# LSTM tiles run by quarters of 16 graphs, with the attention of finished quarters between later steps

## The diff under test

The steps of the LSTM are put in a fixed list of units by quarters of 16 graphs; a window-4 tile of one quarter runs beside window-2 tiles of the next. From the fourth unit on, all gates use the same four PSUM banks, and 46 attention slots (numbers -8 to 37) are spread over the steps by their columns; the other four banks hold the attention. Inside a step TensorE runs the parts of a slot between the products of the gates. From slot 40 on the attention uses all eight banks. The scores of a graph are two matmuls of 64 rows and 256 columns instead of one of 128 rows and 512 columns; the keys are copied once by ScalarE and spread by four DMAs. The copy of the values goes from VectorE to ScalarE, the rolled loops are written out, and several LSTM results reuse the gates' buffers.

```diff
+    units = [in_turn(tile_steps(2, 0, 0), tile_steps(2, 1, 1)), in_turn(tile_steps(3, 0, 0), tile_steps(3, 1, 1))]
+    for q in range(QUARTERS - 1):
+        units.append(in_turn(tile_steps(2, 2 * q + 2, 0) + tile_steps(2, 2 * q + 3, 0), tile_steps(4, q, 1)))
+        units.append(in_turn(tile_steps(3, 2 * q + 2, 0), tile_steps(3, 2 * q + 3, 1)))
+    units.append(tile_steps(4, QUARTERS - 1, 0))
+    FIRST_MIXED = 3
...
+            s.at = GATES_LOW if lane == 1 and u < FIRST_MIXED else GATES_HIGH
+            s.bank_free = {gate: bank_count[s.at, gate] for gate in (FIRST_STEP if s.first else LATER_STEP)}
...
+    FIRST_SLOT, LAST_SLOT = -2 * GB, GB * (NG + 2) - 1
+    FULL_BANKS_FROM = 40
+    MIXED_SLOTS = ((3, 5, -8, 8), (5, 7, 8, 24), (7, 9, 24, 38))
+    for u0, u1, n0, n1 in MIXED_SLOTS:
+        group = [s for u in range(u0, u1) for s in unit_steps[u]]
+        weights = [COLS[s.p] * (3 if s.first else 8) for s in group]
+        given, past = n0, 0
+        for s, weight in zip(group, weights):
+            past += weight
+            upto = n0 + (2 * past * (n1 - n0) + sum(weights)) // (2 * sum(weights))
+            s.slots = list(range(given, upto))
+            given = upto
+    ALONE_FROM = MIXED_SLOTS[-1][3]
...
-        SLOTS_AFTER = {0: [0], 2: [1], 3: [2, 3], 5: [4], 6: [5, 6, 7]}
-        PE_SLOTS_AFTER = {**SLOTS_AFTER, 6: [5, 6], 7: [7]}
-        POOL_SLOTS_AFTER = {0: [0], 2: [1], 3: [2, 3, 4], 5: [5], 6: [6, 7, 8]}
...
+        SCORES = 2
+
+        def full_banks(n):
+            return n >= FULL_BANKS_FROM
+
+        def group_bank(n):
+            return 4 * (n % 2) if full_banks(n) else 0
+
+        def probt_bank(j):
+            return 5 + 2 * (j % 2) if full_banks(j + 2) else 0
+
+        def weighed_bank(j):
+            return 6 if full_banks(j + 3) and j % 2 else 1
...
+                if group(g + 1):
+                    sp.wait_ge(k_out, g + 2)
+                    sp.wait_ge(cleared, 2 * SKIPS + 1)
+                    need(sp, scores_made, GB * (g - 1))
+                    for h in range(HEADS):
+                        rows = of(h, HD)
+                        sp.dma_start(k_exp[rows, (g + 1) % 3, h % 2], k_t[rows]).then_inc(k_spread, 16)
...
-                    for h in range(HEADS):
-                        rows = of(h, HD)
-                        last = nc.scalar.activation(k_exp[rows, nxt, h], bank[rows, K_AND_V], ACT.Copy)
...
+            def group_out(n):
+                g, b = n // GB, n % GB
+                src = bank[:, group_bank(n)]
+                if b == 0 and group(g + 1):
+                    act.wait_ge(x1t_made, g + 2)
+                    need(act, v_made, g)
+                    need(act, x1t_lo_made, g)
+                    nc.scalar.activation(x1_t[:, (g + 1) % 2], src, ACT.Copy).then_inc(x1t_out, 1)
+                if b == 1 and group(g):
+                    act.wait_ge(v_made, g + 1)
+                    act.wait_ge(cleared, 2 * SKIPS + 1)
+                    need(act, weighed_made, GB * (g - 2))
+                    nc.scalar.activation(v_aug[:, g % 3, :, :, 0:HD].rearrange("p b h w -> p (b h) w"),
+                                         src.rearrange("p (n w) -> p n w", w=HD), ACT.Copy).then_inc(v_out, 1)
+                if b == 2 and group(g + 1):
+                    act.wait_ge(k_made, g + 2)
+                    need(act, k_spread, 16 * HEADS * (g + 1))
+                    nc.scalar.activation(k_t, src, ACT.Copy).then_inc(k_out, 1)
+                if b == 3 and group(g + 1):
+                    act.wait_ge(q_made, g + 2)
+                    need(act, scores_made, GB * (g - 1))
+                    nc.scalar.activation(q_t[:, (g + 1) % 3], src, ACT.Copy, scale=HD ** -0.5).then_inc(q_out, 1)
+
+            def transposed_out(j):
+                if graph(j):
+                    act.wait_ge(probt_made, j + 1)
+                    need(act, weighed_made, j - 1)
+                    nc.scalar.activation(prob_t[:, j % 2], bank[:, probt_bank(j)], ACT.Copy).then_inc(probt_out, 1)
+
+            for s in steps[:PLAIN_STEPS]:
+                if s.before and not s.first:
+                    tanh_of_cell(s.before)
+                for n, gate in enumerate(FIRST_STEP if s.first else LATER_STEP):
+                    activate(s, gate)
+                    if s.before and s.first and n == 1 - s.lane:
+                        tanh_of_cell(s.before)
+            for s in steps[PLAIN_STEPS:]:
+                if not s.slots:
+                    tanh_of_cell(s.before)
+                for i, n in enumerate(s.slots):
+                    exponential(n - 1)
+                    group_out(n)
+                    if i == 0:
+                        tanh_of_cell(s.before)
+                    transposed_out(n - 2)
+                for gate in FIRST_STEP if s.first else LATER_STEP:
+                    activate(s, gate)
+            for n in range(ALONE_FROM, LAST_SLOT + 1):
+                exponential(n - 1)
+                group_out(n)
+                if n == ALONE_FROM:
+                    tanh_of_cell(steps[-1])
+                transposed_out(n - 2)
...
+            for s in steps[:PLAIN_STEPS]:
+                late_state = s.before and s.first and s.lane == 0
+                if s.before and not late_state:
+                    state_of(s.before)
+                cell_of(s)
+                if late_state:
+                    state_of(s.before)
+            for s in steps[PLAIN_STEPS:]:
+                if not s.slots:
+                    state_of(s.before)
+                for i, n in enumerate(s.slots):
+                    scores_part(n)
+                    if i == 0:
+                        state_of(s.before)
+                    group_part(n)
+                cell_of(s)
+            for n in range(ALONE_FROM, LAST_SLOT + 1):
+                scores_part(n)
+                if n == ALONE_FROM:
+                    state_of(steps[-1])
+                group_part(n)
...
-                    nc.tensor.matmul(by_head(bank[:, SCORES + m]), q_t[:, now, of(b)],
-                                     k_exp[:, now, :, of(b)], start=True, stop=True).then_inc(scores_made, 1)
...
+            def scores(n):
+                g, b = n // GB, n % GB
+                if n == FIRST_SLOT:
+                    for gate in LATER_STEP:
+                        pe.wait_ge(gate_active[gate], PLAIN_FORGETS if gate == GATE_F else PLAIN_DONE)
+                if b == 1 and group(g + 2):
+                    pe.wait_ge(hsum_made, g + 3)
+                    need(pe, resid_made, g + 2)
+                    need(pe, masked_made, n)
+                    for i in range(GB):
+                        last = nc.tensor.transpose(bank[:, SCORES + i // 2, 2 * T + i % 2 * T:3 * T + i % 2 * T],
+                                                   h_sum[:, of(i)], ident[:])
+                    last.then_inc(ht_made, 1)
+                if graph(n):
                     if b == 0:
...
+                        pe.wait_ge(k_spread, 16 * HEADS * (g + 1))
+                        pe.wait_ge(q_out, g + 1)
+                    if b == 2 and group(g + 2):
+                        pe.wait_ge(resid_made, g + 3)
+                    need(pe, masked_made, n)
+                    for half in range(HEADS // 2):
+                        rows = of(half, 2 * HD)
+                        last = nc.tensor.matmul(bank[:, SCORES + half, 0:2 * T].rearrange("p (h c) -> p h c", h=2),
+                                                q_t[rows, g % 3, of(b)], k_exp[rows, g % 3, :, of(b)],
+                                                start=True, stop=True)
+                    last.then_inc(scores_made, 1)
+
+            def transposed(n):
+                j = n - 2
+                g, b = n // GB, n % GB
+                if graph(j):
+                    pe.wait_ge(prob_made, j + 1)
+                    if full_banks(n):
+                        need(pe, probt_out, j - 1)
+                    else:
+                        need(pe, probt_out, j)
+                        if b == 0:
+                            need(pe, x1t_out, min(g + 2, NG))
+                        elif b == 1:
+                            need(pe, v_out, min(g + 1, NG))
+                        elif b == 2:
+                            need(pe, k_out, min(g + 2, NG))
+                        else:
+                            need(pe, q_out, min(g + 2, NG))
                     for h in range(HEADS):
...
+                        last = nc.tensor.transpose(by_head(bank[:, probt_bank(j)])[:, h], by_head(prob[:, j % 3])[:, h], ident[:])
                     last.then_inc(probt_made, 1)
...
+
+            def weighed(n):
+                j = n - 3
+                if graph(j):
+                    g, b = j // GB, j % GB
+                    pe.wait_ge(probt_out, j + 1)
+                    if b == 0:
+                        pe.wait_ge(v_out, g + 1)
+                    need(pe, attended_made, j - 1 if full_banks(n) else j)
```

(250 more changed lines are left out.)

744 lines of the change are left out of this document (265 added, 479 removed).

## The program it belongs to

```python
h = relu(einsum('ts,bsh->bth', adj, x @ Wg0 + bg0))
h = relu(einsum('ts,bsh->bth', adj, h @ Wg1 + bg1))
for p in range(1, 5):
    nw = T // p
    wins = h[:, :nw * p, :].reshape(B * nw, p, H)
    last = lstm_last(Wih[p-1], Whh[p-1], bih[p-1], bhh[p-1], wins)
    h = h.at[:, arange(nw) * p + (p - 1), :].set(last.reshape(B, nw, H))
x = layernorm(x + h)
q, k, v = heads(x @ W)                       # 4 heads of 32
scores = einsum('bhid,bhjd->bhij', q, k) / sqrt(32) + where(adj == 0, -inf, 0)
x = layernorm(x + einsum('bhij,bhjd->bhid', softmax(scores), v))
```

## The kernel as it stood

| what | value |
|---|---|
| median of three runs | 553.16 us (552.56 to 554.67) |
| the profiled execution's own time | 554.58 us |
| its span in the profile | 552.7 us |
| PE (TensorE matmul) busy | 513.5 us (93%) |
| PEld (weight loads, which overlap PE) busy | 415.5 us (75%) |
| DVE (VectorE) busy | 412.8 us (75%) |
| ACT (ScalarE) busy | 378.5 us (68%) |
| POOL (GpSimd) busy | 300.6 us (54%) |

### Profiler output for the unedited kernel

The page is one execution under the profiler, slowest core; times in us unless marked ns, Lnnn a source line. Parts: engine busy times, 40 slices in busy tenths (PEclk is TensorE's granted clock), DMA queues, the critical chain, the costliest instruction groups (busy, mean ns, idle before and its releaser), DMA issues. The chain is left out here.

```text
span 552.7 us, 10318 instructions
## 1 busy us (share of the span) xinstructions
PE 513.5 (93%) x2884; PEld 415.5 (75%) x2884; DVE 412.8 (75%) x949; ACT 378.5 (68%) x796; POOL 300.6 (54%) x395
## 2 busy tenths in 40 slices
PE   5999999789999899999999988799999999999994
PEld 3888888567777889888777866577777777777773
DVE  1566668877777776676667686688888888888886
ACT  1578777566765577577556545688788888888783
POOL 1245556763334332332545365458877888787755
PEclk9999999899999999999999998899999999999997
DMA  4511100000000000000000000001111111111001
GB/s 141 165 58 38 56 21 0 19 1 0 2 0 0 1 1 0 0 0 1 1 1 0 21 0 20 20 19 41 39 38 38 38 38 41 55 55 38 21 20 57
DMA packets 29930, 15.27 MB, mean 28 GB/s; under 512 B 944, under 2 KB 29904, under 8 KB 29904
## 3 DMA queue, kind: packets, MB, share of 16 engines
q1 hardware_dynamic: 29408, 14.62, 9.0%
q10 hardware_dynamic: 496, 0.34, 0.2%
HBM read 10.76 MB, written 4.19 MB: 27 GB/s over the span
## 5 line engine op out<-in xcount | busy, mean ns | idle before, releaser
L595 ACT ACTIVATE late<-bank,gate_bias 128x512 f32<-128x512 f32 (+1 forms) x252 | 143.9, 638 | 30.6 <-PE bank L949 28.9
L480 POOL TENSOR_TENSOR seq_lo<-late,seq_hi 128x512 f32 (+3 forms) x36 | 45.3, 1259 | 104.8 <-DVE seq_hi L751 104.8
L654 ACT ACTIVATE late<-late,neg_max 128x128 f32<-128x128 f32 x256 | 81.3, 391 | 21.7 <-DVE neg_max L838 21.6
L900 PE MATMUL bank<-seq_lo,wih_hi 128*128 (+2 forms) x252 | 93.8, 372 | 2.4 <-POOL seq_lo L506 2.4
L895 PE MATMUL bank<-seq_hi,wih_hi 128*128 (+2 forms) x252 | 95.1, 377 | 0.9 <-ACT late L595 0.9
L896 PE MATMUL bank<-seq_hi,wih_lo 128*128 (+2 forms) x252 | 93.3, 370 | 0.0
L601 ACT ACTIVATE late<-late 128x512 f32<-128x512 f32 (+1 forms) x72 | 41.9, 582 | 69.7 <-DVE late L737 39.5
L480 POOL TENSOR_TENSOR state_lo<-late,state_hi 128x512 fp32r<-128x512 f32 (+1 forms) x36 | 46.1, 1281 | 65.4 <-DVE state_hi L751 65.4
L746 DVE SCALAR_TENSOR_TENSOR late<-late 128x512 f32<-128x512 f32 (+1 forms) x72 | 52.7, 731 | 31.9 <-ACT late L601 21.0
L733 DVE SCALAR_TENSOR_TENSOR late<-late 128x512 f32<-128x512 f32 (+1 forms) x72 | 62.0, 861 | 18.7 <-ACT late L595 18.5
L1020 PE MATMUL bank<-early 128*128 128x512 f32 x128 | 67.4, 609 | 0.0
(11 more groups left out here) (94 smaller groups left out, 1018.1 us busy)
## 6 DMA issues: line engine op xcount, KB each, us to landing
early<-in_x SPq DMA_DIRECT2D x32, 256.0 KB, 2.8
out_x<-late SPq DMA_DIRECT2D x16, 256.0 KB, 2.2
early<-in_L_gnn_Wih SPq DMA_DIRECT2D x1, 768.0 KB, 5.0
early<-in_L_gnn_Whh SPq DMA_DIRECT2D x1, 768.0 KB, 7.4
early<-in_L_gnn_Wih SPq DMA_DIRECT2D x1, 256.0 KB, 3.1
wqkv<-in_L_gnn_W ACTq DMA_DIRECT2D x1, 192.0 KB, 4.7
w<-in_L_gnn_Wg ACTq DMA_DIRECT2D x1, 64.0 KB, 2.1
adj_nat<-in_adj SPq DMA_DIRECT2D x1, 64.0 KB, 2.3
```

The costliest lines, as they stand in the source:

```text
L480: nc.gpsimd.tensor_tensor(lo, shaped(state[:, s.stream], s.p), hi.bitcast(F32), ALU.subtract).then_inc(state_lo_made, 1)
L595: nc.scalar.activation(gates[:, s.stream, gate, 0:COLS[s.p]], bank[:, gates_at(s, pair) + gate, 0:COLS[s.p]], ACT.Tanh, bias=gate_bias[:, ...
L654: last = nc.scalar.activation(by_head(prob[:, m])[:, h], by_head(masked[:, m])[:, h], ACT.Exp, bias=neg_max[:, m, h:h + 1])
L900: return nc.tensor.matmul(dst, hi, x_lo, start=False, stop=stop)
```

## On the chip

The kernel now needs 17.4% more time.

The changed kernel takes 649.19 us, median of four runs (646.31 to 652.86), against 553.86 us before: a ratio of 1.174 (95% interval 1.171 to 1.178). It is 95 us slower, where 524 us had been predicted.

A forecast was written before the change was run, and what follows sets the result against it. TensorE was taken to bound both the LSTM and the attention. From 553 us the three terms took 14, 8 and 10 us, giving 521; 3 us added for new waits at shared banks made 524 us, range 500 to 548.

The forecast's parts named there:

- third term: 38 attention graphs moved between LSTM steps cost near 2.9 us each instead of 3.1, and attention's starting stalls shrink: about 10 us.
- second term: Attention alone: without three key copies and VectorE's value copy, four-graph groups take about 11.3 us instead of 12.55, saving 8 us.
- first term: Attention scores: two halves on different rows and banks overlap, saving about 0.22 us of 0.91 per graph, 14 us over 64.
- The rival that I named: Mixed steps: fixed engine orders through one PSUM bank add 1 to 1.5 us waits in each of 38, ending near 568 us.

## Review

### Why the prediction was wrong

**The main cause.** The kernel became 95 us slower (553.9 to 649.2 us) because the attention's parts are badly placed in the engines' fixed orders: TensorE meets them before their data are there, two of the producers stand behind LSTM work that they do not need, and the longer of the waits that follow on TensorE are succeeded by stretches at half its clock. (A slot is the attention's work for one graph, a group four graphs.) Three edits of order, with all slots left between the LSTM steps as the change has them, bring it from 649.2 to 578.0 us, 71 of the 95 us:

- TensorE's transposes of x1 (the normalized rows of the next group) at the end of a group's first slot, as they were, and not at its head: 649.2 to 620.0 us.
- VectorE's division of the weighted sum ahead of the running step's cell (the LSTM's update of its state), not behind it: to 599.1 us.
- GpSimd's joining of the LSTM halves (h_sum) ahead of the low half of the step before (the rest that the high half of its result leaves): to 578.0 us.

The wrong place of the x1 transposes slows even the kernel before: with them moved to the head and nothing else, it took 585.0 instead of 554.5 us.

**What failed: the third term of the sum, "38 graphs between LSTM steps cost TensorE's work, near 2.9 us each", with 3 us for new waits.** From the first slot at 198 us to the last step's gate activations at 534 us lie 336 us. The LSTM products of these steps, by the starts of the matmuls (0.23 us for 512 columns, 0.153 us for 336), are 138 us, so a graph cost (336 - 138) / 38 = 5.2 us, with every wait of that stretch put on the graphs. With the three edits the same stretch took 284 us, 3.9 us a graph. The 2.9 us itself was not read from a row: TensorE was busy for 48.84 of 50 us in the attention alone, which of 3.14 us a graph is 3.06. I had counted TensorE's work and left to a rival what the five queues do to each other. A chain through VectorE, GpSimd and TensorE shows how such a wait comes about (GpSimd's and TensorE's timelines of the changed kernel at 250 us; L410 makes the low half of a step, L462 h_sum, L935 its transposes):

```profile
249.37 1.27 POOL L410 TENSOR_TENSOR seq_lo<-lstm,seq_hi 128x512 fp32r<-128x512 f32 x1 [4.16 <-DVE seq_hi L672]
250.60 1.27 POOL L462 TENSOR_TENSOR shared<-seq_hi,seq_lo 128x512 f32<-128x512 f32 x1
```

```profile
251.93 1.11 PE L935 MATMUL bank<-ident,shared 128*128 128x128 f32 x4 [3.76 <-POOL shared L462]
```

GpSimd had waited 4.16 us for VectorE's part of a step's result, and made its low half, before it began h_sum, which needs neither; TensorE then stood 3.76 us in front of the transposes with products of the gates behind them. Nothing in the busy shares of before shows this: GpSimd was at 54%.

The Trainium skill, "Perfetto Trace Analysis", section "Optimization Strategy", says that regimes between which the most-contended engine changes may gain from being interleaved. Here TensorE was the busiest engine in both stages (50.00 and 48.84 of 50 us), so the runs do not test that case; with the orders put right the kernel with slots between the steps took 578.0 us and the one with all slots apart (none between the steps) 586.9, and as the change had them, 649.2 and 646.0, no clear difference.

**The second term, groups of 11.3 us once the key copies are gone, failed for the same reason.** Where the attention ran alone, a group took 15.8 to 17.1 us instead of 12.55. The copies did leave the chain, but the new first item of a group waited 2.4 us for x1. With all slots apart and the x1 transposes at the end, a group took 12.05 us: the lighter ScalarE and the cheaper scores together were worth half a microsecond. The sum had 1.25 us here and, in its first term, 4 x 0.22 = 0.9 us more for the scores. TensorE was busy 46.78 of 48 us there, so what ScalarE no longer did could not shorten the group much further.

**What the sum left out: the clock.** Waits were counted at their length. With all slots apart and the x1 transposes at the head, the same matmuls kept TensorE busy for 550.1 us at a mean clock of 0.903; with the transposes at the end, 513.6 us at 0.959. Of the 59 us between these two kernels 36.5 are longer matmul time. In the changed kernel's steady groups a wait of 2.4 us is followed by about 6 us in which the granted clock is 0.52 of full speed, near the lower of its two levels (1.2 of 2.4 GHz), and the scores take 1.16 us instead of 0.64. The Trainium skill, in "TensorE: Matmul & The Clock Gate", section "HAM oscillation — how this bites in real kernels", tells of a kernel whose every tile starts slow after a wait; the trace agrees, with those 1.16 and 0.64 us.

**What held.** The first term, for the scores by themselves: split into two matmuls of 64 rows, those of a graph fell from 0.85 to 0.91 us to 0.64 us from start to start; 0.22 us had been forecast as the gain. The same page of the Trainium skill, section "The mechanism" of its part on packing small matmuls, says that tiles at different row positions of the array overlap. The time saved, a quarter to three tenths with as many columns in all, fits, but no run here changed the row positions alone. The rival that I named, 1 to 1.5 us of waits in each of 38 mixed steps, was the right kind of cause as to the fixed orders; that the shared PSUM bank costs time, which it also held, is not shown, since the three edits left it shared. Its 568 us was too low: it had neither the slow clock nor the waits after the last step.

**What stays open.** The kernel with the three edits is still 24 us above the one before, and 54 us above the forecast. Between the steps a graph still costs 3.9 us and not 2.9, some 36 us over 38 graphs, whose cause no run separates. For the new order of the LSTM units the sum had no term, and the traces point at it: the first 18 steps took 85.6 us (109.3 to 194.9) for 66 us of products at the same paces, with waits where one window length follows another within a quarter (6.8 us for the low half of a tile's result), and with all slots apart the last LSTM activations began at 359.7 us, where before they began at 338.6, 21 us earlier. The order of the units, the four gate banks and the buffers that are reused were not undone alone.

### What to carry to other kernels

When work of two stages is woven into fixed per-engine orders, follow each hand-over through every queue that it passes, and put a producer ahead of the work in its own queue that it does not depend on, and a consumer behind what is ready. Free time in the busy shares does not show whether such an order fits. Where the trace shows the clock falling after a wait, price the wait together with the slow stretch behind it.

### What the runs showed of the hardware

Waits on TensorE cost more than twice their length here. In the kernel with no slot between the steps, moving one set of transposes took away 93.9 - 71.5 = 22.4 us of idle time and, with it, 36.5 us of busy time for the same 3,012 matmuls: 58.9 us, 2.6 times the idle time. The groups of that kernel took about 17 us with one wait of 2.4 us in each, and over 51 us of them the mean clock was 0.80.

In the changed kernel a wait of 2.40 us was followed by transposes 1.05 us apart from the next matmul instead of 0.53 (596.32 to 597.37, 602.67 to 603.20). The clock is the column after POOL; the first window below follows that wait. Not every wait did this: after one of 1.54 us, in the second window, the clock was at full speed.

```profile
596.32:602.67 6.35, 6.35 (x28) 5.37 (x29) 3.23 (x13) 2.36 (x6) 3.59 (x5) 0.52 0.08 24
245.27:247.77 2.50, 2.50 (x14) 1.77 (x14) 1.61 (x3) 1.12 (x2) 0.00 (x0) 1.00 0.00 0
```
